# Convolution and spectral block on eight cores: all transposes of x1 in halves of 64 rows, and the inverse transform along w on 32 rows per product

## The chip, the cores and the metric

The kernel runs on all 8 cores of one Trainium2 chip, one image of the batch per core, and no core sends anything to another. A time is the device time of the slowest core in microseconds; a smaller one is better. The profile pages below are of core 5, the slowest of the profiled execution.

## The reference

The input x is 8 images of 32 channels of 512 x 512 in float32. Two layers follow each other, each with a group norm over 16 groups of 2 channels in front of it and the input added behind it.

```python
# layer 0: 3x3 convolution on int8-valued data, scales taken over the whole tensor
qx, sx = _quantize_per_tensor(_gn(x))       # s = max|t|, q = clip(round(t * 127 / s))
out = lax.conv_general_dilated(qx, qw, padding=((1, 1), (1, 1)))
x = x + out * (sx * sw / (127 * 127)) + bias
# layer 1: spectral convolution, 32 x 16 modes of a 2-d real transform of 512 x 512
xf = jnp.fft.rfft2(_gn(x), norm='ortho')
y = jnp.einsum('ijab,ejab->eiab', R, xf[:, :, ix, :16])
x = x + jnp.fft.irfft2(zeros.at[:, :, ix, :16].set(y), norm='ortho')
```

The maximum of the whole normalised tensor scales the quantisation, so each core has to read all 8 images before it can start on its own.

## The kernel before, in words

The code is written engine by engine by hand, with semaphores between them. SyncE (SP), ScalarE (ACT) and GpSimd (POOL) issue the transfers, each in its written order. A queue of the profile is q1 for SP's, q10 for ACT's and q0 for POOL's transfers; q8 and q14 fetch instructions.

**Stage 1, statistics.** 128 pairs of channels, 2 MB each, come in through `ring`. TensorE sums columns (L743), ScalarE sums and squares, VectorE takes maxima (L509).

**Stage 2, x1, the loop `for i in range(T + 20)` on each engine, with T = 32 chunks.** A chunk is 16 of the image's rows in all channels, 128 partitions x 2048 numbers, 1 MB. All loads of chunks are issued by SP (L274): 14 fit in `ring`, and each further one waits until an older chunk has been stored to `x1_scratch` (L334, POOL; 18 chunks are stored, 14 stay in `ring`). In its round i, TensorE does for chunk i-4 `turn_x1(.., 0)` and `turn_x1(.., 1)` (L807), `conv(i-2, 0)` (L789), then `turn_x1(.., 2)` and `turn_x1(.., 3)` (L802), `conv(i-2, 1)` (L789), and `along_w1(i-5)` (L821), the forward transform along w. VectorE quantises a chunk (L602, L607, L611, L616 to L620) and adds the two halves of a convolution to x (`combine`, L627). ScalarE scales half a chunk (L384), copies the turned chunk out of PSUM (`turned`, L397 and L395, two instructions a pair) and squares x1 (L405). The products of `conv` wait for VectorE's L627 of the chunk before it, and L627 waits for `conv`.

A transpose is a matrix product with a block of x1 as the stationary operand and the identity `id_s` as the moving one. For the first two blocks of 128 columns (v = 0, 1) the 128 rows are already turned in two halves of 64 rows, which stand in different row groups of TensorE and go to two banks of PSUM (L807, 16 instructions a chunk). The other two blocks (v = 2, 3) are turned whole (L802, 8 instructions a chunk).

In a program every product is two instructions, the weight load (PEld) and the matmul (PE); a float32 product that is no transpose is issued twice.

**Stage 3, the middle.** Rows are turned (L833), transformed along h (L843), combined (L852), normalised, multiplied with R (L905), turned (L922) and transformed back along h (L933). SP loads R (L290), the weights of the inverse transforms (L293 and L294) and then the stored chunks of x1 again (L308).

**Stage 4, the inverse along w.** For each chunk TensorE makes 4 products of 512 columns (L948). `rows_buf` holds for each chunk 128 rows, 32 for each group g of image rows; the weights `w_inverse_s`, 128 x 2048, hold a block of 32 x 512 on the diagonal and zeros elsewhere, so the product for g has 32 rows that count. VectorE adds it to x1 in two halves (L720), and ACT stores the chunk (L492). A chunk's two PSUM halves are `ps[n % 2]`, so TensorE waits with chunk n for VectorE's chunk n-2. The load of chunk n for n from 21 on waits for the store of chunk n-21.

Of the kernel before, what the change touches and what calls it, by code (L numbers as in the profile page):

```python
# [20 lines left out]
ACT = mybir.ActivationFunctionType  # L21
AXX = mybir.AxisListType.X

C = 32
HW = 512
# [12 lines left out]
def build(nc, x, xo, wt, bias, rt, eh, ew, gh, ei, ident, mean, gsel, bsel, comb, gsum, gbc, pavg, negm, out):  # L38
# [5 lines left out]
    XS = 14  # L44
# [3 lines left out]
    FC = NJ * HW  # L48
# [6 lines left out]
    with ctx:  # L55
        def sb(name, shape, dt=F32):
            return ctx.enter_context(nc.sbuf_tensor(name, shape, dt))
# [7 lines left out]
        area = sb("area", [128, 16384])  # L65
# [3 lines left out]
        rows_buf = sb("rows_buf", [128, 2 * FC])  # L69
# [4 lines left out]
        id_s = sb("id_s", [128, 128])  # L74
# [27 lines left out]
        ps = [ctx.enter_context(nc.psum_tensor(f"ps{k}", [128, 2048], F32)) for k in range(2)]  # L102


        def bank(k, p=128):
            return ps[k // 4][0:p, (k % 4) * 512:(k % 4 + 1) * 512]
# [12 lines left out]
        x1_turned = area[:, 2 * q_size + FC:2 * q_size + 3 * FC].rearrange("p (s v f) -> p s v f", s=2, v=4)  # L119
# [6 lines left out]
        r_size = KM * KM * C  # L126
        r_s = area[:, 0:r_size]
        v_turned_flat = area[:, r_size:r_size + 2 * FC]
        v_turned = v_turned_flat.rearrange("p (g c k) -> p g c k", g=8, c=C)
        w_inverse_s = area[:, r_size + 2 * FC:r_size + 3 * FC]  # L130
        tail = r_size + 3 * FC
        tmix = area[:, tail:tail + C * 2 * KM].rearrange("p (i o y) -> p i o y", i=C, o=2)
        h_inverse_s = area[:, tail + C * 2 * KM:tail + C * 2 * KM + HW]
# [6 lines left out]
        def xslot(k):  # L140
            return ring[:, k * FC:(k + 1) * FC]
# [19 lines left out]
        def order(n):  # L161
            return (KEPT + n) % T
# [184 lines left out]
        def _(act):  # L347
# [41 lines left out]
            def turned(t, pair):  # L389
                act.wait_ge(x1_transposed, 2 * t + pair + 1)  # L390
                if t >= 2 and pair == 0:
                    act.wait_ge(w_transform_done, t - 1)
                for k in range(2):
                    if pair:
                        last = act.activation(x1_turned[:, t % 2, 2 + k], bank(4 + k), ACT.Copy)  # L395
                        continue
                    last = act.activation(  # L397
                        x1_turned[:, t % 2, 0:2].rearrange("p v (g k m) -> p k (v g) m", g=4, k=2)[:, k],
                        bank(4 + k).rearrange("p (s m) -> p s m", m=64), ACT.Copy)
                last.then_inc(x1_transposed_copied, 1)  # L400

# [322 lines left out]
        def _(pe):  # L724
            mm = nc.tensor.matmul
# [42 lines left out]
            for n in range(3):  # L768
                last = nc.tensor.transpose(bank(0, NT)[:, 128 * n:128 * n + 128],
                                           stat[:, (n + 1) * NT:(n + 2) * NT], id_s[:])  # L770
# [24 lines left out]
            def turn_x1(t, v):  # L795
                if v == 0:
                    pe.wait_ge(x1_half_done, 2 * t + 2)
                if t or v:
                    pe.wait_ge(x1_transposed_copied, 2 * t + v // 2)
                for g in range(4):  # L800
                    if v >= 2:
                        last = nc.tensor.transpose(bank(4 + v % 2)[:, 128 * g:128 * g + 128],  # L802
                                                   xslot(t % XS)[:, g * HW + 128 * v:g * HW + 128 * v + 128], id_s[:])
                        continue
                    for k in range(2):
                        c0 = 256 * (v % 2) + 64 * g
                        last = nc.tensor.transpose(bank(4 + k)[:, c0:c0 + 64],  # L807
                                                   xslot(t % XS)[64 * k:64 * k + 64,
                                                                 g * HW + 128 * v:g * HW + 128 * v + 128],
                                                   id_s[64 * k:64 * k + 64, 64 * k:64 * k + 64])  # L810
                if v % 2:
                    last.then_inc(x1_transposed, 1)
# [88 lines left out]
            for n in range(4):  # L901
                for kk in range(4):
                    for j in range(4):
                        md = (4 * kk + j) * KM + 4 * n
                        last = mm(bank(n)[32 * j:32 * j + 32, 128 * kk:128 * kk + 128], x2[:, 4 * md:4 * md + 32],  # L905
                                  r_s[:, md * C:(md + 4) * C], start=True, stop=True)
                last.then_inc(mixed_done, 1)
            for n in range(4):
                pe.wait_ge((mixed_in_sbuf_scalar, mixed_in_sbuf_vector)[n % 2], n // 2 + 1)
                for kk in range(4):  # L910
                    last = nc.tensor.transpose(bank(4 + n)[:, 128 * kk:128 * kk + 128],
                                               rows_buf[:, HW * n + 128 * kk:HW * n + 128 * kk + 128], id_s[:])
# [5 lines left out]
            for o in range(2):  # L918
                for n in range(4):
                    for p in range(0, 128, 32):  # L920
                        v = (p // 32 + o) % 2
                        last = mm(bank(o)[p:p + 32, 128 * n:128 * n + 128],  # L922
                                  ymix[:, 4 * KM * n + 2 * KM * v:4 * KM * n + 2 * KM * v + 2 * KM], id_s[:],
                                  start=True, stop=True)
# [5 lines left out]
            for j in range(8):  # L930
                for c in range(4):
                    for q4 in range(4):
                        last = mm(bank(j)[32 * q4:32 * q4 + 32, 128 * c:128 * c + 128],  # L933
                                  tmix[:, 4 * j + c].rearrange("p o y -> p (o y)"),
                                  h_inverse_s[:, 128 * q4:128 * q4 + 128],
                                  start=True, stop=True)
# [6 lines left out]
            for n in range(T):  # L943
                if n >= 2:
                    pe.wait_ge(out_done, 2 * (n - 1))
                t = order(n)
                for g in range(4):
                    last = mm(ps[n % 2][:, HW * g:HW * g + HW], rows_buf[:, t * 4 * C:(t + 1) * 4 * C],  # L948
                              w_inverse_s[:, HW * g:HW * g + HW], start=True, stop=True)
                    if g % 2:  # L950
                        last.then_inc(inverse_done, 1)


def constants(NB):

    f = np.float64
    th = 2 * np.pi / HW
    p, j, w = np.arange(128), np.arange(NJ), np.arange(HW)
    k = np.arange(NS)
    hr = 16 * (p // 4)[:, None] + 4 * j[None, :] + (p % 4)[:, None]  # L960
    eh = np.zeros((128, NJ, 64))
    eh[:, :, :NK] = np.concatenate([np.cos(th * hr[..., None] * k), np.sin(th * hr[..., None] * k)], -1)
    eh = eh.reshape(128, NJ * 64)
    ky = np.arange(KM)
    a = th * w.reshape(4, 128).T[..., None] * ky
    ew = (np.concatenate([np.cos(a), np.sin(a)], -1) / HW).reshape(128, 4 * 2 * KM)
    kx = np.concatenate([np.arange(KM), -np.arange(1, KM + 1)])
    a = th * kx[:, None] * w.reshape(HW // 16, 4, 4).transpose(1, 0, 2).reshape(HW)
    gh = np.concatenate([np.cos(a), -np.sin(a), np.zeros((2 * 2 * KM, HW))])
    cy = np.where(ky == 0, 1.0, 2.0)[:, None] / HW  # L970
    a = th * ky[:, None] * w
    ei = np.kron(np.eye(4), np.concatenate([cy * np.cos(a), -cy * np.sin(a)]))
    t, r = np.arange(NB * NG), np.arange(128)
    gsel = (t[:, None] % NG) == (r[None, :] % C) // GC
    bsel = (t[:, None] // NG) == NB - 1
    same = ((r[:, None] % C) // GC) == ((r[None, :] % C) // GC)
    gsum = same
    gbc = same * (r[:, None] < C) / f(GC * HW)
    pavg = same * ((r[:, None] // C) == (r[None, :] // C)) / f(GC)
    comb = np.zeros((2, 64, 2, 2, KM, 2))  # L980
    for kk in range(KM):
        re0, im0 = ((0, kk, 1.0), (1, NS + kk, -1.0)), ((0, NS + kk, -1.0), (1, kk, -1.0))
        re1, im1 = ((0, kk + 1, 1.0), (1, NS + kk + 1, 1.0)), ((0, NS + kk + 1, 1.0), (1, kk + 1, -1.0))
        for half, re, im in ((0, re0, im0), (1, re1, im1)):
            for terms, sign, ri, v in ((re, 1.0, 0, 0), (im, 1.0, 0, 1), (im, -1.0, 1, 0), (re, 1.0, 1, 1)):
                for cs, row, a in terms:
                    comb[cs, row, half, ri, kk, v] = sign * a
    comb = comb.reshape(128, 128)
    return {n: np.ascontiguousarray(v, dtype=np.float32) for n, v in dict(
        eh=eh, ew=ew, gh=gh, ei=ei, ident=np.eye(128),  # L990
        mean=np.repeat(np.arange(128)[:, None] % C == 0, 128, 1), negm=np.full((128, C), -1.0 / (GC * HW * HW)),
        gsel=gsel, bsel=bsel, comb=comb, gsum=gsum, gbc=gbc, pavg=pavg).items()}
# [28 lines left out]
```

## Time and profile before

| | us |
|---|---|
| median of 3 runs | 1227.56 |
| lowest and highest | 1224.68 and 1236.5 |
| profiled execution, its time | 1226.45 |
| its span on core 5 | 1224.7 |
| spans of the 8 cores | 1213.0 to 1224.7 |

1.75 us of the profiled execution's time lie outside of the span. Stage 1 ends at about 822 us, stage 2 runs from 840 to 1046, stage 3 to 1083, stage 4 to the end. Times in the text are microseconds from the span's start.

### The profile page before, as it was taken

The numbers are of one execution on the slowest core, as the hardware profiler recorded it, in microseconds if no ns is written. First come the engines' busy times: TensorE is split into PE (matmuls) and PEld (weight loads), VectorE is DVE, ScalarE is ACT, GpSimd is POOL, SyncE is SP. The second block draws the span as 40 slices with busy tenths as digits, with TensorE's granted clock in tenths as the row PEclk, the third lists the DMA queues.
The fourth block names the chain that finished last, engine by engine and source line by source line (L and its number), as shares of the span: only waits on it lengthen the run. The fifth ranks groups of instructions, "written<-read, shape, count | busy, mean of one in ns | idle before, by whom it ended". The sixth has DMA issues, their size and how long they took to land.

```text
span 1224.7 us, 15576 instructions; the slowest of 8 cores (1213.0 to 1224.7 us)
## 1 busy us (share of the span) xinstructions
PE 875.4 (71%) x6567; PEld 303.6 (25%) x6567; DVE 836.3 (68%) x485; ACT 781.5 (64%) x909; POOL 17.3 (1%) x36
## 2 busy tenths in 40 slices
PE   4676666666676676766666766663999898799990
PEld 0111111111111111111111111111555555654440
DVE  2666687767666776667766677678988886257770
ACT  3767687777777777777767777784888888310000
POOL 2000000000000000000000000000100000000000
PEclk9999965555555555555555555566999999899995
DMA  9999999999999999999999999949999932689999
GB/s 277 328 330 340 338 333 339 337 338 333 339 338 331 339 338 319 339 341 329 340 337 332 335 334 335 336 151 324 330 323 323 328 98 70 187 292 323 328 364 335
DMA packets 53732, 380.55 MB, mean 311 GB/s; under 512 B 6464, under 2 KB 7712, under 8 KB 7840
## 3 DMA queue, kind: packets, MB, share of 16 engines
q1 hardware_dynamic: 46080, 327.06, 81.2%
q10 hardware_dynamic: 4608, 33.56, 7.6%
q0 software_dynamic: 2976, 18.95, 3.7%
q8 instruction: 52, 0.85, 0.3%
q14 instruction: 16, 0.13, 0.0%
HBM read 327.12 MB, written 52.43 MB: 310 GB/s over the span
## 4 chain that ended last, share of the span: by engine, by line
DMA 44%; PE 28%; SPq 10%; ACT 9%; DVE 4%; issue 2%; DVEq 0%; ACTq 0%
DMA ring<-in_x 44%; SPq L264 10%; PE ps L948 9%; PE ps L789 7%; ACT area L367 7%; PE ps L802 3%; PE ps L743 3%; PE ps L821 2%; PE ps L807 2%; ACT area L351 1%; PE ps L763 1%; DVE x L542 1%; DVE x L509 1%; PE ps L933 1%; DVE ring L627 1%
## 5 line engine op out<-in xcount | busy, mean ns | idle before, releaser
L509 DVE TENSOR_REDUCE x<-area 128x1 f32<-128x4096 f32 x126 | 556.7, 4420 | 251.6 <-ACT area L367 251.5
L743 PE MATMUL ps<-ring,negm_s 128*32 128x512 f32 x2048 | 482.1, 1035 | 156.4 <-DMA ring<-in_x 154.4
L367 ACT ACTIVATE area<-ring,x 128x4096 f32<-128x4096 f32 x126 | 467.3, 3709 | 11.6 <-DVE x L509 7.3
L351 ACT ACTIVATE area<-ps 128x512 f32<-128x512 f32 x128 | 76.3, 596 | 135.0 <-PE ps L743 134.7
L763 PE MATMUL ps<-partial_sums,mean_s 128*128 128x1 f32 x256 | 72.6, 353 | 116.2 <-ACT area L351 116.2
L743 PEld LDWEIGHTS ps<-ring,negm_s 128*32 128x32 f32 x2048 | 54.1, 138 | 373.8 <-DMA ring<-in_x 327.2
L763 PEld LDWEIGHTS ps<-partial_sums,mean_s 128*128 128x128 f32 x256 | 61.7, 300 | 334.8 <-ACT area L351 334.8
L948 PE MATMUL ps<-area,rows_buf 128*128 128x512 f32 x256 | 110.1, 592 | 0.9 <-DVE rows_buf L710 0.9
L789 PE MATMUL ps<-area,weights_q 128*32 128x512 bf16 x1533 | 99.4, 388 | 13.4 <-DVE area L618 4.6
L627 DVE SCALAR_TENSOR_TENSOR ring<-ps,sc,ring 128x1024 f32<-128x1024 f32 x64 | 80.7, 1282 | 19.4 <-PE ps L789 18.5
L720 DVE TENSOR_TENSOR ring<-ps,ring 128x1024 f32<-128x1024 f32 x50 | 61.2, 1224 | 26.3 <-PE ps L948 26.3
L357 ACT ACTIVATE x<-ps 128x1 f32<-128x1 f32 x128 | 21.9, 171 | 84.0 <-PE ps L763 84.0
L405 ACT ACTIVATE area<-ring,qtab 128x2048 bf16<-128x2048 f32 x32 | 64.2, 2007 | 0.0
L948 PEld LDWEIGHTS ps<-area,rows_buf 128*128 128x128 f32 x256 | 48.6, 190 | 61.9 <-issue 61.9
L789 PEld LDWEIGHTS ps<-area,weights_q 128*32 128x32 bf16 x1533 | 36.4, 97 | 54.6 <-issue 19.3
L384 ACT ACTIVATE area<-ring,qtab 128x1024 int16<-128x1024 f32 x32 | 39.8, 1251 | 13.3 <-DVE area L607 8.0
L397 ACT ACTIVATE area<-ps 128x512 f32<-128x512 f32 x64 | 34.8, 598 | 20.0 <-PE ps L807 20.0
L821 PE MATMUL ps<-area,ew_s 128*32 128x128 f32 x1024 | 37.2, 280 | 3.4 <-issue 3.4
L802 PE MATMUL ps<-id_s,ring 128*128 128x128 f32 x256 | 35.4, 281 | 4.0 <-ACT area L397 3.3
L395 ACT ACTIVATE area<-ps 128x512 f32<-128x512 f32 x64 | 34.7, 600 | 5.2 <-PE ps L802 5.0
L821 PEld LDWEIGHTS ps<-area,ew_s 128*32 128x32 f32 x1024 | 30.5, 113 | 11.1 <-issue 5.2
L802 PEld LDWEIGHTS ps<-id_s,ring 128*128 128x128 f32 x256 | 27.5, 141 | 16.2 <-ACT area L397 13.9
(137 smaller groups left out, 345.4 us busy)
## 6 DMA issues: line engine op xcount, KB each, us to landing
ring<-in_x SPq DMA_DIRECT2D x256, 1024.0 KB, 33.8
ring<-in_xo SPq DMA_DIRECT2D x32, 1024.0 KB, 30.9
out<-ring ACTq DMA_DIRECT2D x25, 1024.0 KB, 31.2
x_scratch<-ring POOLq DMA_DIRECT2D x18, 1024.0 KB, 19.8
ring<-x_scratch SPq DMA_DIRECT2D x11, 1024.0 KB, 15.6
area<-x_scratch SPq DMA_DIRECT2D x7, 1024.0 KB, 11.3
out<-area ACTq DMA_DIRECT2D x7, 1024.0 KB, 37.9
area<-in_rt SPq DMA_DIRECT2D x1, 4096.0 KB, 16.5
```

The lines of the kernel that those rows point to most:

```text
L264: sp.dma_start(gslot(n % NGS)[:, c * FC:(c + 1) * FC], x_chan[GC * n + c]).then_inc(group_landed[n % NGS][c], 16)
L351: act.activation(sum_scrap, bank(n % 4), ACT.Identity, accum_out=partial_sums[:, n:n + 1]).then_inc(group_partial_sums_done, 1)
L367: act.activation(squares_buf[:, n % 2], gslot(n % NGS), ACT.Square, bias=st(1, n), accum_out=st(2, n)).then_inc(squares_done, 1)
L405: act.activation(square_scrap, xslot(t % XS), ACT.Square, bias=qtab[:, 3:4], accum_out=square_sums[:, t:t + 1]).then_inc(x1_squares_done, 1)
L509: nc.vector.tensor_reduce(st(3, n), squares_buf[:, n % 2], AXX, ALU.max).then_inc(largest_square_done, 1)
L627: nc.vector.scalar_tensor_tensor(out=half, in0=ps[0][:, h * HF:(h + 1) * HF], scalar=col(26), in1=half, op0=ALU.mult, op1=ALU.add).then_in ...
L743: last = mm(bank(n % 4)[32 * g:32 * g + 32, :], negm_s[:], gslot(n % NGS)[:, j * HW:(j + 1) * HW], start=(j < 4), stop=(j >= 4))
L763: mm(bank(4 + n % 4)[:, 0:1], mean_s[:], partial_sums[:, n:n + 1], start=True, stop=True).then_inc(group_mean_done, 1)
L789: last = mm(ps[0][32 * cg:32 * cg + 32, HW * g:HW * g + HW], weights_q[:, (3 * a + dw) * C:(3 * a + dw + 1) * C], src[:, 1 + dw:1 + dw + H ...
L802: last = nc.tensor.transpose(bank(4 + v % 2)[:, 128 * g:128 * g + 128], xslot(t % XS)[:, g * HW + 128 * v:g * HW + 128 * v + 128], id_s[:])
L821: last = mm(ps[1][32 * g:32 * g + 32, 1024 + 128 * (t % 4):1024 + 128 * (t % 4) + 128], ew_s[:, 32 * v:32 * v + 32], x1_turned[:, t % 2, v ...
L948: last = mm(ps[n % 2][:, HW * g:HW * g + HW], rows_buf[:, t * 4 * C:(t + 1) * 4 * C], w_inverse_s[:, HW * g:HW * g + HW], start=True, stop ...
```

## The change

All four blocks of a chunk are turned in halves of 64 rows, so L802's 8 instructions of 128 columns become 16 of 64 columns, and ScalarE's two copies of the second pair write in the pattern of the first pair. In stage 4 the product for g takes rows 32g to 32g + 31 of `rows_buf` and of `w_inverse_s`. The 4 products of a chunk so stand in four row groups, and the weights shrink to 128 x 512: the transfer at L294 is 256 KB where it was 1 MB.

```diff
--- before.py
+++ after.py
@@ -127,7 +127,7 @@
         r_s = area[:, 0:r_size]
         v_turned_flat = area[:, r_size:r_size + 2 * FC]
         v_turned = v_turned_flat.rearrange("p (g c k) -> p g c k", g=8, c=C)
-        w_inverse_s = area[:, r_size + 2 * FC:r_size + 3 * FC]
+        w_inverse_s = area[:, r_size + 2 * FC:r_size + 2 * FC + HW]
         tail = r_size + 3 * FC
         tmix = area[:, tail:tail + C * 2 * KM].rearrange("p (i o y) -> p i o y", i=C, o=2)
         h_inverse_s = area[:, tail + C * 2 * KM:tail + C * 2 * KM + HW]
@@ -391,11 +391,9 @@
                 if t >= 2 and pair == 0:
                     act.wait_ge(w_transform_done, t - 1)
                 for k in range(2):
-                    if pair:
-                        last = act.activation(x1_turned[:, t % 2, 2 + k], bank(4 + k), ACT.Copy)
-                        continue
                     last = act.activation(
-                        x1_turned[:, t % 2, 0:2].rearrange("p v (g k m) -> p k (v g) m", g=4, k=2)[:, k],
+                        x1_turned[:, t % 2, 2 * pair:2 * pair + 2].rearrange(
+                            "p v (g k m) -> p k (v g) m", g=4, k=2)[:, k],
                         bank(4 + k).rearrange("p (s m) -> p s m", m=64), ACT.Copy)
                 last.then_inc(x1_transposed_copied, 1)
 
@@ -798,10 +796,6 @@
                 if t or v:
                     pe.wait_ge(x1_transposed_copied, 2 * t + v // 2)
                 for g in range(4):
-                    if v >= 2:
-                        last = nc.tensor.transpose(bank(4 + v % 2)[:, 128 * g:128 * g + 128],
-                                                   xslot(t % XS)[:, g * HW + 128 * v:g * HW + 128 * v + 128], id_s[:])
-                        continue
                     for k in range(2):
                         c0 = 256 * (v % 2) + 64 * g
                         last = nc.tensor.transpose(bank(4 + k)[:, c0:c0 + 64],
@@ -945,8 +939,8 @@
                     pe.wait_ge(out_done, 2 * (n - 1))
                 t = order(n)
                 for g in range(4):
-                    last = mm(ps[n % 2][:, HW * g:HW * g + HW], rows_buf[:, t * 4 * C:(t + 1) * 4 * C],
-                              w_inverse_s[:, HW * g:HW * g + HW], start=True, stop=True)
+                    last = mm(ps[n % 2][:, HW * g:HW * g + HW], rows_buf[32 * g:32 * g + 32, t * 4 * C:(t + 1) * 4 * C],
+                              w_inverse_s[32 * g:32 * g + 32, :], start=True, stop=True)
                     if g % 2:
                         last.then_inc(inverse_done, 1)
 
@@ -969,7 +963,7 @@
     gh = np.concatenate([np.cos(a), -np.sin(a), np.zeros((2 * 2 * KM, HW))])
     cy = np.where(ky == 0, 1.0, 2.0)[:, None] / HW
     a = th * ky[:, None] * w
-    ei = np.kron(np.eye(4), np.concatenate([cy * np.cos(a), -cy * np.sin(a)]))
+    ei = np.tile(np.concatenate([cy * np.cos(a), -cy * np.sin(a)]), (4, 1))
     t, r = np.arange(NB * NG), np.arange(128)
     gsel = (t[:, None] % NG) == (r[None, :] % C) // GC
     bsel = (t[:, None] // NG) == NB - 1
```

The order on the engines stays. TensorE in a round of stage 2, from `turn_x1(.., 2)` to `along_w1`; ps1 holds the turned blocks, ps0 the convolution, and the names in brackets are semaphores. Before:

```order
L802 MATMUL ps1<-id_s,ring 128x128 [waits x1_transposed_copied]
L802 MATMUL ps1<-id_s,ring 128x128 x3
L789 MATMUL ps0<-area,weights_q 32x512 [waits x1_half_done,quantised_done]
L789 MATMUL ps0<-area,weights_q 32x512 x23
L821 MATMUL ps1<-area,ew_s 32x128 [waits x1_transposed_copied]
L821 MATMUL ps1<-area,ew_s 32x128 x15
```

After, in the same place (L801 is the transpose, L787 the convolution, L815 the transform):

```order
L801 MATMUL ps1<-id_s,ring 128x64 [waits x1_transposed_copied]
L801 MATMUL ps1<-id_s,ring 128x64 x7
L787 MATMUL ps0<-area,weights_q 32x512 [waits x1_half_done,quantised_done]
L787 MATMUL ps0<-area,weights_q 32x512 x23
L815 MATMUL ps1<-area,ew_s 32x128 [waits x1_transposed_copied]
L815 MATMUL ps1<-area,ew_s 32x128 x15
```

The pair of transpose rows stands once for each of the two blocks: it held 1 + 3 transposes and holds 1 + 7. A round's products (each a weight load and a matmul, a product along w twice) grow from 48 + 16 + 8 + 32 = 104 to 48 + 16 + 16 + 32 = 112; the waits stay what they were.

## Rows read from the trace of the kernel before

**Rows 1.** The page, part 2: the span in 40 slices, clock and DMA busy in tenths

```profile
DVE  2666687767666776667766677678988886257770
PEclk9999965555555555555555555566999999899995
DMA  9999999999999999999999999949999932689999
```

**Rows 2.** Part 4: the chain that ended last, share of the span by line

```profile
DMA ring<-in_x 44%; SPq L264 10%; PE ps L948 9%; PE ps L789 7%; ACT area L367 7%; PE ps L802 3%; PE ps L743 3%; PE ps L821 2%; PE ps L807 2%; ACT area L351 1%; PE ps L763 1%; DVE x L542 1%; DVE x L509 1%; PE ps L933 1%; DVE ring L627 1%
```

**Rows 3.** Windows: stretch, length, busy us (instructions) per engine, clock, DMA share, GB/s

```profile
878.21:990.92 112.71, 101.67 (x1891) 63.00 (x1891) 99.12 (x116) 96.38 (x132) 7.08 (x13) 1.00 0.98 319
990.92:1034.00 43.08, 43.05 (x834) 27.44 (x836) 35.41 (x41) 37.82 (x54) 0.00 (x0) 1.00 0.01 3
1083.00:1224.70 141.70, 110.11 (x256) 48.56 (x256) 78.85 (x65) 0.00 (x0) 0.00 (x0) 0.91 0.96 326
```

**Rows 4.** Timeline of VectorE, one chunk at 1008 us and the next one's first instruction

```profile
1007.62 0.80 DVE L602 TENSOR_SCALAR area<-ring,qtab 128x1024 int16<-128x1024 f32 x1
...
1013.01 0.80 DVE L602 TENSOR_SCALAR area<-ring,qtab 128x1024 int16<-128x1024 f32 x1
```

**Rows 5.** The chain in order of time: a round of TensorE at 1018 us, and stage 2's end

```profile
1017.87 0.64 PE ps L807 x13
1018.51 1.41 PE ps L789 x22
1019.92 1.02 PE ps L802 x8
...
1022.36 0.87 PE ps L821 x32
...
1035.79 1.11 PE ps L802 x8
```

**Rows 6.** Timeline of TensorE's weight loads: starts after a gap that nothing of the profile explains

```profile
915.11 0.36 PEld L821 LDWEIGHTS ps<-area,ew_s 128*32 128x32 f32 x12 [0.78 <-issue]
...
922.74 0.27 PEld L807 LDWEIGHTS ps<-id_s,ring 64*128 64x128 f32 x6 [1.31 <-issue]
```

**Rows 7.** Windows from the end of one such gap to the end of the next

```profile
908.19:915.11 6.92, 6.42 (x127) 4.12 (x126) 6.37 (x7) 6.41 (x9) 0.55 (x1) 1.00 1.01 329
915.11:922.74 7.63, 6.46 (x128) 4.17 (x128) 6.69 (x9) 5.38 (x8) 1.09 (x2) 1.00 0.99 318
```

**Rows 8.** DMA queues of a window (packets, MB, share of 16 engines): 915.20 to 920.20, then 920.20 to 922.60, then 878.21 to 990.92

```profile
q1 hardware_dynamic: 110, 0.79, 56.6%
q0 software_dynamic: 115, 0.86, 40.7%
...
q8 instruction: 1, 0.02, 4.8%
...
q8 instruction: 15, 0.25, 1.1%
```

**Rows 9.** The chain in the middle; and a row of the list of transfers (count, size, us to landing)

```profile
1063.04 3.21 issue
1066.25 2.79 PE ps L905 x43
...
area<-in_ei SPq DMA_DIRECT2D x1, 1024.0 KB, 7.9
```

**Rows 10.** Windows at stage 4's start

```profile
1086.00:1090.00 4.00, 4.00 (x11) 1.76 (x10) 3.01 (x3) 0.00 (x0) 0.00 (x0) 1.00 0.48 174
1090.00:1094.00 4.00, 4.00 (x10) 1.71 (x9) 2.73 (x3) 0.00 (x0) 0.00 (x0) 1.00 0.79 326
```

**Rows 11.** Timeline of stage 4: first and last additions, first store

```profile
1083.63 26.85 PE L948 MATMUL ps<-area,rows_buf 128*128 128x512 f32 x62 [0.88 <-DVE rows_buf L710]
...
1088.60 20.94 ACTq L492 DMA_DIRECT2D out<-ring  x7
...
1193.78 1.22 DVE L720 TENSOR_TENSOR ring<-ps,ring 128x1024 f32<-128x1024 f32 x1 [0.42 <-PE ps L948]
```

## The prediction

> **What bounds the kernel now.** I read the busy digits and the chain first, then one stretch after the other. Of the DMA's 40 digits the first 26 are 9, one is 4 (the end of stage 1), five are 9 again, then come 3, 2, 6 and 8, and the last four are 9 [rows 1]; the chain's largest item is stage 1's loads, 44% [rows 2]. So there are three parts. Stage 1 is bound by transfers, and the change touches nothing in it. In stage 2's second half and in the middle the DMA is idle and engines set the pace. Stage 4's end is again a matter of transfers: the last addition starts at 1193.78 [rows 11], the span ends at 1224.7, and what lies between is stores that are queued.
>
> Stage 2 is the heart of the case, and it has two regimes. From 990.92 on TensorE is busy for 43.05 of 43.08 us with the DMA at 0.01 [rows 3]. That looks as if TensorE alone were the bound. But VectorE starts its L602 at 1007.62 and again at 1013.01, 5.39 us later [rows 4], and its instructions of a round fill that time. TensorE's round is 0.64 + 1.41 + 1.02 + 1.41 + 0.87 = 5.35 us [rows 5], with the convolution twice. Two engines have the same period within 0.04 us, and a faster TensorE finds VectorE in its way at once.
>
> Between 878.21 and 990.92 the DMA share is 0.98, and TensorE did 1891 matmuls [rows 3], which at 104 a round are 18.2 rounds of 6.20 us. No engine needs 6.20 us. What is lost are gaps of about a microsecond before some weight load, in the middle of a group, put down to "issue", nothing that the profile shows: 0.78 us at 915.11, 1.31 us at 922.74 [rows 6]. I asked for windows from one gap's end to the next one's: each holds 126 to 128 matmuls and as many weight loads [rows 7], 253 instructions or so, and with the few waits between them the count is always the same. The queue q8, kind "instruction", moved 15 packets, 0.25 MB, in the 112.71 us of the stretch [rows 8], one every 7.51 us, some 16.7 KB for some 256 instructions. So TensorE's instructions come in blocks by DMA, and a gap is the end of a block whose successor isn't there. The gap at 915.11 had ended, and from 915.20 to 920.20 the loads' queue and the stores' queue moved packets and q8 none; its packet came between 920.20 and 922.60 [rows 8], and the next gap ended at 922.74. The block was asked for when the one before it began, and needed 7 to 8 us because two full queues stood beside it. The block's work is shorter than that: 126.5/104 = 1.22 rounds of 5.35 us, 6.5 us. Hence a period of 7.5 us and a gap of 1.0.
>
> By the Trainium skill, page "Runtime: NRT & Kernel Launch", section "Instruction fetch mechanics", instructions are fetched in blocks of 256, the next while the current one is executed, and crossing a block's end is mostly hidden. The size agrees with the rows, the hiding doesn't in this stretch.
>
> **The change part by part.** *Transposes.* Eight of 128 columns cost 1.02 us, sixteen of 64 columns 0.64 us [rows 5], and the new ones have exactly the second form: 0.38 us less TensorE per round, 5.35 to 4.97. From 990.92 until VectorE has quantised its last chunk (about 1023) this is worth nothing, since VectorE's 5.39 us are next. After it come two rounds with a convolution, which TensorE sets, and two groups of transposes that are waited for (1.11 us for one of them [rows 5]): 4 x 0.38 = 1.5 us gained. Bounds 0 (ScalarE's copies are next) and 3.0, if the last group is at a lower clock and gains double. ScalarE's copies keep their length and count: nothing.
>
> *Instructions.* Each round has 8 products more, 16 instructions. As long as the blocks arrive every 7.51 us whatever TensorE does, the same 1891 matmuls are done by 990.92, but at 112 a round they are 16.9 rounds, not 18.2. The 1.30 rounds that are missing are made up at VectorE's 5.39 us: + 7.0 us. The DMA was full for about two blocks more ahead of 878.21 with rounds in progress; the same rate, 1.30/15 x 2 x 5.39, gives + 0.9. Together + 7.9. The bounds: + 3 if the stores, which come later now, leave the queues a little emptier and a block takes 7.2 us (0.3 x 15 blocks less), + 11 if the DMA stays full for two blocks longer at 7.5 in place of 1.13 x 5.39 = 6.1 us each. I take 7.9, the value of the row's own period.
>
> *The middle.* The transfer at L294 is 256 KB instead of 1 MB; it took 7.9 us, and at 319 GB/s [rows 3] 0.79 MB less is 2.5 us less in front of the two chunk loads behind it. In that time TensorE stands for 3.21 us in its L905 [rows 9], again "issue", so I take it for a block that waits for these transfers. The added instructions are 32 x 16 = 512 by then, two whole blocks, so the block ends where it did. Then 43 matmuls took 2.79 us where, at the stretch's full clock, some 1.3 would do. A gain between 0 (q8 isn't behind them) and 2.5 + 1.5 = 4.0; I take 1.5, since q8 had its turn beside full queues in stage 2 as well.
>
> *Stage 4.* 256 matmuls took 110.11 us [rows 3], 0.43 us each, 3.44 a chunk. In four row groups they can run side by side. The trace has no 32-row product of 512 columns; the nearest rows are L821, 32 in 0.87 us (27 ns each, four column groups, 128 columns), against 107 ns for a quarter of 0.43 us, a factor 4, and the half transposes, 0.04 us each against 0.13 for a whole one [rows 5]. VectorE needs 2 x 1.22 = 2.44 us a chunk [rows 11], so any factor over 1.41 makes it the pace. That would be 32 us if the stage were bound there. It isn't: from 1083 to the end the DMA is at 0.96 with 326 GB/s [rows 3], and 32 stores and 11 loads have to go through. What can be gained is its idle time at the start: 0.48 and 0.79 of the two windows up to 1094 [rows 10], 0.52 x 4 + 0.21 x 4 = 2.9 us, and a first store at 1088.60 [rows 11] that comes about 1.4 us sooner (the 1.72 us of half a chunk's products shrink to a quarter). The first is gained by half or so, as stores are issued every 2.5 instead of 3.4 us: 1.4 + 1.3 = 2.7 us. Bounds 0 and 4.3. Later stores find the same full DMA.
>
> By the Trainium skill, page "TensorE: Matmul & The Clock Gate", Part 3, four products of 32 rows and 512 columns ran 3.07 times as fast; that is over 1.41 too, and the sum stays.
>
> The sum: - 1.5 + 7.9 - 1.5 - 2.7 = + 2.2 us. Against the profiled execution's 1226.45 us that is 1228.7; it lies 1.1 us under the median of 1227.56, so the forecast is **1229.8 us**. Its own range, from the bounds that fall together easily, is 1223 to 1237.
>
> **The rivals.** *The gap is a fixed price.* If a block were asked for late, a shorter work would bring the request forward, and a block would cost its work plus 1.0 us: 4.97 + 1.0/1.13 = 5.86 us a round, 0.34 less than 6.20, - 6.2 us over 18.2 rounds. With the three gains 6.2 + 5.7 = 11.9: 1215.7 us. For it: the gaps differ little. Against it: 5 us without a q8 packet after each gap, where in an idle DMA the packet would come at once.
>
> *Fetching doesn't bind.* Rounds at VectorE's 5.39 us: 0.81 x 18.2 = 14.7 us less, with the other gains 20.4, 1207 us. This is what the skill's "mostly hidden" (page and section above) would give. Against it stand the 15 packets and their gaps.
>
> *The DMA stays full much longer.* This is the slower side. Loads of chunks wait for stores (L274), stores for L627, and L627 for TensorE. A round of 126.5/112 = 1.13 a block is 6.65 us, while the DMA needs 2.1 MB/0.319 = 6.6 us for a round's store and load. If it is still moving them when the remaining 9 rounds run, each block costs 7.51 in place of 6.1 us: eight blocks are + 11 us, 1241 us. It decides from six blocks on, 1238. For it: every store is later by up to 13 us. Against: the volume is fixed, and a full DMA ends it at the same time; only idle slots prolong it.
>
> *No overlap in the row groups.* Stage 4 stays at 3.44 us a chunk, its 2.7 us are lost: 1232.5, within the forecast's range.
>
> **How the numbers follow.** Forecast 0.65, fixed price 0.17, fetching doesn't bind 0.05, DMA full longer 0.10, no overlap 0.03. Both regimes of stage 2 are measured in the rows, and what I infer is only when a block is asked for, which is why the fixed price keeps a sixth. The range of 1215 to 1238 us takes in the forecast's, the fixed price and the lower part of the slow case. A measurement of this kernel can tell about 1%, 12.3 us, from no change. Faster by more than that (under 1215.3) are the fifth hundredth of the unbound fetch and half of the fixed price: 0.13. Slower (over 1239.8) is most of the slow case: 0.09. The rest, 0.78, is within 1%.
>
> **What the profile after would show.** Stage 2's transposes should read 0.64 us for 16 in both groups of a round. Between 880 and 990 the windows from gap to gap should still be 7.5 us long with 126 or so matmuls, the gaps grown from 1.0 to 1.9 us (7.5 less 1.13 x 4.97), and fewer than 17 rounds done. If the windows shrink to 6.6 us with gaps of 1 us, the price is fixed and I am wrong to the fast side. After the stores have ended VectorE should be without idle time and TensorE idle for 0.4 us a round. In the middle the 3.2 us before the second half of L905 should be shorter by one or two. In stage 4 L948's successor should be busy for far less of the time, VectorE back to back for the first 21 chunks, then waiting for loads, and the end should stand some 2 us nearer to the stage's start. The forecast fails most if the clock of 1.00 in that stretch [rows 1, 3] falls because of longer gaps; L905 shows a gap of 3.21 us with half the speed behind it [rows 9], and 1.9 us is under that.

## The result and the profile after

The changed kernel takes 1230.62 us (median of 20 runs, 1226.33 to 1233.78), the kernel before in the same runs 1226.35 us (20 runs). The ratio is 1.0028, 95% interval 1.0014 to 1.0041: 3.4 us slower. The forecast was 2.2 us slower, and no difference of over 1%.

The page of the profile after is of core 0. First the clock and DMA digits and the queue of instruction blocks, which answer to [rows 1, 8]:

```profile
PEclk9965565555555555555555555557989999887655
DMA  8999999999999999999999999959999902699999
q8 instruction: 54, 0.88, 0.3%
```

The q8 row of the whole execution has 54 packets; the added 512 instructions are two of them. Now the windows that answer to [rows 3]; here the full DMA's stretch is the one between two gap ends, 866.00 and 982.02:

```profile
866.00:982.02 116.02, 94.56 (x1893) 56.76 (x1893) 91.04 (x106) 89.44 (x122) 7.63 (x14) 0.94 0.99 320
990.00:1023.00 33.00, 31.96 (x712) 20.11 (x708) 32.31 (x39) 32.05 (x47) 0.00 (x0) 1.00 0.01 2
1087.40:1228.40 141.00, 52.20 (x256) 13.95 (x256) 73.26 (x64) 0.00 (x0) 0.00 (x0) 0.64 0.97 327
```

TensorE again did some 1890 matmuls in 15 blocks, as in [rows 3], in 7.73 us a block where it was 7.51. But these are 1893/112 = 16.9 rounds where the kernel before did 18.2. The 1.3 rounds that are missing are most of the loss: at VectorE's 5.39 us they are 7.0 us. The engine was less busy than before, 94.6 us of 116 against 101.7 of 112.7. The windows from one gap's end to the next one's, beside [rows 7]:

```profile
889.48:897.50 8.02, 7.19 (x126) 4.20 (x127) 4.57 (x6) 5.28 (x7) 0.00 (x0) 0.79 1.01 319
897.50:905.12 7.62, 5.74 (x126) 3.61 (x126) 6.90 (x9) 5.17 (x7) 1.09 (x2) 1.00 0.98 325
905.12:913.12 8.00, 5.85 (x128) 3.63 (x127) 6.34 (x9) 7.44 (x11) 0.54 (x1) 1.00 0.99 330
913.12:922.04 8.92, 7.55 (x128) 4.13 (x127) 5.45 (x7) 5.91 (x8) 0.55 (x1) 0.81 1.00 323
```

Each has the 126 to 128 matmuls of a block. The first three last 7.6 to 8.0 us where [rows 7] have 6.9 and 7.6; the fourth, with the granted clock at 0.81, lasts 8.9. In the second and third the work is 5.7 to 5.9 us where it was 6.4, and the gaps have taken what was saved. On the timeline of the weight loads they are twice those of [rows 6]:

```profile
905.12 0.38 PEld L801 LDWEIGHTS ps<-id_s,ring 64*128 64x128 f32 x9 [1.97 <-issue]
...
913.12 0.77 PEld L787 LDWEIGHTS ps<-area,weights_q 128*32 128x32 bf16 x19 [2.44 <-issue]
```

Once the DMA is idle, VectorE sets the round. Its L600 (L602 before) starts every 5.39 us as in [rows 4], while TensorE now has idle time (31.96 us busy of 33.00 in the window from 990):

```profile
1012.83 0.80 DVE L600 TENSOR_SCALAR area<-ring,qtab 128x1024 int16<-128x1024 f32 x1
...
1018.22 0.81 DVE L600 TENSOR_SCALAR area<-ring,qtab 128x1024 int16<-128x1024 f32 x1
...
1023.61 0.80 DVE L600 TENSOR_SCALAR area<-ring,qtab 128x1024 int16<-128x1024 f32 x1
```

In the middle two waits stand in the chain, at L899 (L905 before, [rows 9]) and at L927, the inverse along h:

```profile
1063.03 2.53 PE ps L899 x85
1065.56 2.28 issue
1067.84 2.77 PE ps L899 x43
...
1077.31 3.91 PE ps L927 x132
1081.21 1.65 issue
1082.87 3.71 PE ps L927 x124
```

Stage 4, beside [rows 11]: 8 matmuls of a chunk are done in 1.14 us, three times as fast as the 3.44 before, and VectorE adds without a pause until it waits for chunks to be loaded.

```profile
1091.80 1.14 PE L942 MATMUL ps<-area,rows_buf 32*128 32x512 f32 x8 [1.04 <-DVE ring L718]
...
1156.77 2.35 DVE L718 TENSOR_TENSOR ring<-ps,ring 128x1024 f32<-128x1024 f32 x2 [3.54 <-DMA ring<-x_scratch]
```

To compare kernels I cut each trace at instructions that all have, on each of the 8 cores, and take the mean over them: Q, from VectorE's first to its last quantising instruction; E, from there to the last product along w of stage 2; M, the middle, from there to the first product of stage 4; S, from there to the end. P is the mean time of a block of 256 TensorE instructions while the DMA is full, in windows of the same stretch; other cuts of the stretch move it by about 0.1 us.

| kernel | products a round | Q | E | M | S | P | ratio to before (95%) |
|---|---|---|---|---|---|---|---|
| before | 104 | 180.1 | 26.4 | 36.4 | 141.1 | 7.62 | |
| changed | 112 | 188.1 | 24.0 | 37.6 | 139.8 | 7.71 | 1.0028 (1.0014 to 1.0041) |
| e1 halves alone | 112 | 187.7 | 24.0 | 38.5 | 140.2 | 7.66 | 1.0054 (1.0035 to 1.0074) |
| e2 inverse alone | 104 | 176.9 | 26.7 | 36.8 | 138.7 | | 0.9982 (0.9965 to 1.0000) |
| e3 all whole | 96 | 172.5 | 28.1 | 37.1 | 140.2 | 7.63 | 0.9971 (0.9948 to 0.9993) |
| e4 whole up to 19 | 96, 112 | 172.4 | 24.3 | 40.3 | 137.9 | 7.62 | 0.9947 (0.9928 to 0.9967) |
| e5 before, small loads | 104 | 165.4 | 25.7 | 37.1 | 140.4 | 6.59 | |
| e6 changed, small loads | 112 | 166.7 | 23.8 | 36.6 | 138.0 | 6.07 | |
| e7 before and dummies | 112 | 188.5 | 27.2 | 36.4 | 140.2 | 7.65 | |
| e8 whole up to 23 | 96, 112 | 172.6 | 24.0 | 36.4 | 138.4 | | 0.9894 (0.9862 to 0.9925) |
| e9 the same, shifted | 96, 112 | 172.2 | 25.1 | 41.6 | 139.4 | | 0.9943 (0.9924 to 0.9961) |
| e10 as e8, again | 96, 112 | 172.0 | 23.8 | 37.3 | 139.6 | | 0.9910 (0.9892 to 0.9929) |

Single traces move by about 1 us in M and S, and Q of the unchanged stage 2 was 180.1 us in one chip's trace (before) and 176.9 in another's (e2). Compare therefore e1 to e4 with each other (one chip), e5 to e8, and e9 with e10; e5, e6 and e7 were each run once. e8's numbers are of cores 4 to 7 and e9's of cores 0 to 5, since in each trace two of the other cores stood at a lower clock.

**The gaps, counted.** I took every gap of over 0.6 us in TensorE's work while the DMA is full (868 to 978 us, all cores) and numbered TensorE's instructions from the trace's first, waits included. In before, changed, e1, e2 and e7 there are 397 such gaps, and each stands before instruction 187 or 188 of a group of 256. In before, changed, e1 and e7 a gap ended 0.7 to 1.4 us after a q8 packet of 16384 bytes had ended (tenth to ninetieth percentile), and the next packet started 5.1 to 5.3 us after instruction 187 (median). In e5 and e6, with idle time on the DMA (905 to 975 us), it started after 1.2 and 1.4 us, and there is no such gap. e3, whose blocks hold 7.3 us of work, has one. So a gap is the wait for a block, and with a full DMA its packet comes late.

A second measure needs no windows: from VectorE's first instruction on chunk 7 to that on chunk 23 a round took 6.26 us before, 6.72 in the changed kernel, 6.73 in e1, 6.75 in e7, 6.05 in e2 and 5.74 in e3. At 126.5 products a block that is 7.6 us a block in all of them but e2, where it is 7.4. Single cores lie between 7.2 and 7.9.

### The profile page after: what moved, and what is told of

It reads as the page before. It is cut to its first block, busy times and chain, and to the rows that moved or that the text cites. A ratio compares the mean times of both kernels' runs of the same rounds, so it can differ in the third digit from the quotient of the medians.

```text
span 1228.4 us, 16088 instructions; the slowest of 8 cores (1216.9 to 1228.4 us)
## 1 busy us (share of the span) xinstructions
PE 813.5 (66%) x6823; PEld 263.4 (21%) x6823; DVE 831.3 (68%) x485; ACT 780.5 (64%) x909; POOL 17.3 (1%) x36
## 4 chain that ended last, share of the span: by engine, by line
DMA 49%; PE 15%; DVE 9%; SPq 9%; ACT 9%; issue 4%; DVEq 0%; ACTq 0%
DMA ring<-in_x 44%; SPq L264 9%; ACT area L367 7%; PE ps L787 5%; DMA out<-ring 4%; PE ps L741 3%; PE ps L801 2%; DVE ring L718 2%; DVE ring L625 2%; PE ps L815 2%; DMA ring<-x_scratch 1%; ACT area L351 1%; PE ps L761 1%; DVE area L605 1%; DVE area L600 1%
## 5 line engine op out<-in xcount | busy, mean ns | idle before, releaser
L787 PE MATMUL ps<-area,weights_q 128*32 128x512 bf16 x1533 | 103.5, 401 | 18.7 <-issue 8.3
L942 PE MATMUL ps<-area,rows_buf 32*128 32x512 f32 x256 | 52.2, 883 | 29.3 <-DVE ring L718 24.1
L718 DVE TENSOR_TENSOR ring<-ps,ring 128x1024 f32<-128x1024 f32 x50 | 57.3, 1215 | 16.2 <-DMA ring<-x_scratch 14.1
L801 PE MATMUL ps<-id_s,ring 64*128 64x64 f32 x1024 | 48.6, 236 | 11.6 <-issue 7.3
L787 PEld LDWEIGHTS ps<-area,weights_q 128*32 128x32 bf16 x1533 | 37.3, 99 | 58.6 <-issue 24.3
L384 ACT ACTIVATE area<-ring,qtab 128x1024 int16<-128x1024 f32 x32 | 40.3, 1266 | 13.4 <-DVE area L605 8.0
L801 PEld LDWEIGHTS ps<-id_s,ring 64*128 64x128 f32 x1024 | 39.3, 145 | 33.2 <-issue 18.8
L815 PE MATMUL ps<-area,ew_s 128*32 128x128 f32 x1024 | 37.2, 283 | 7.3 <-issue 7.3
L815 PEld LDWEIGHTS ps<-area,ew_s 128*32 128x32 f32 x1024 | 30.7, 114 | 14.8 <-issue 9.0
L942 PEld LDWEIGHTS ps<-area,rows_buf 32*128 32x128 f32 x256 | 13.9, 248 | 66.3 <-DVE ring L718 50.9
L600 DVE TENSOR_SCALAR area<-ring,qtab 128x1024 int16<-128x1024 f32 x32 | 25.7, 804 | 0.1
```

What stands on the lines that cost most here:

```text
L718: nc.vector.tensor_tensor(half, ps[n % 2][:, h * HF:(h + 1) * HF], half, ALU.add).then_inc(out_done, 1)
L787: last = mm(ps[0][32 * cg:32 * cg + 32, HW * g:HW * g + HW], weights_q[:, (3 * a + dw) * C:(3 * a + dw + 1) * C], src[:, 1 + dw:1 + dw + H ...
L801: last = nc.tensor.transpose(bank(4 + k)[:, c0:c0 + 64], xslot(t % XS)[64 * k:64 * k + 64, g * HW + 128 * v:g * HW + 128 * v + 128], id_s[ ...
L815: last = mm(ps[1][32 * g:32 * g + 32, 1024 + 128 * (t % 4):1024 + 128 * (t % 4) + 128], ew_s[:, 32 * v:32 * v + 32], x1_turned[:, t % 2, v ...
```

## The experiments

**One part alone.** e1 is the changed kernel with the inverse of before, e2 the kernel before with the changed inverse:

```diff
--- e2 against before
-        w_inverse_s = area[:, r_size + 2 * FC:r_size + 3 * FC]
+        w_inverse_s = area[:, r_size + 2 * FC:r_size + 2 * FC + HW]
...
-                    last = mm(ps[n % 2][:, HW * g:HW * g + HW], rows_buf[:, t * 4 * C:(t + 1) * 4 * C],
-                              w_inverse_s[:, HW * g:HW * g + HW], start=True, stop=True)
+                    last = mm(ps[n % 2][:, HW * g:HW * g + HW], rows_buf[32 * g:32 * g + 32, t * 4 * C:(t + 1) * 4 * C],
+                              w_inverse_s[32 * g:32 * g + 32, :], start=True, stop=True)
```

> The kernel before with the transposes' half of the change alone: all blocks in halves of 64 rows, the inverse along w as it was. Theory A (a block of TensorE's instructions arrives every 7.6 us while the DMA is full, so 112 products a round are slower than 104): from VectorE's first to its last quantising instruction (mean over the cores) 188 us as in the changed kernel, 180 before; from there to the last product along w 24.3 us instead of 26.7; the whole 1.004 to 1.006 of before. Theory B (a gap is a fixed price of 1 us a block): 174 us in the first stretch, the whole 0.993.

> The kernel before with the inverse along w on 32 rows a product alone, and its weights in 256 KB. Stage 2 stays at 180 and 26.7 us. If stage 4 gains what the DMA was idle at its start, 1.4 us (what the two profiles differ by) to 2.7 us (my sum), the whole is 0.998 to 0.999 of before; if the smaller load shortens the middle as I forecast, 1.5 us more, 0.997. If the middle is set by where the instruction blocks end and not by that load, it stays within 1 us of before's 36.0 us from the last product along w of stage 2 to the first of stage 4.

The halves alone cost 0.54%, 6.5 us, and the inverse alone gains 0.18%, 2.2 us. The two sum to 4.3 us, the change measured 3.4; e2's interval reaches 1, so its gain alone is at the edge of what the runs can tell. e1's Q and E are the changed kernel's. e2's Q was expected at 180 us and came out at 176.9 with stage 2 unchanged, so on this one chip the halves cost 10.8 us in Q and give back 2.7 in E. e2's M is 36.8 us: the smaller transfer at L294 did not shorten it.

**Fewer products, more work.** e3 turns all four blocks whole; e4 does it for chunks 0 to 19 and has the changed inverse:

```diff
--- e3 against before (with "t < 20" in place of True, e4 against e2)
-                    if pair:
-                        last = act.activation(x1_turned[:, t % 2, 2 + k], bank(4 + k), ACT.Copy)
+                    if True:
+                        last = act.activation(x1_turned[:, t % 2, 2 * pair + k], bank(4 + k), ACT.Copy)
...
-                    if v >= 2:
+                    if True:
```

> The opposite of the change: all four blocks of a chunk are turned whole, 8 + 8 instructions a chunk, so 96 products a round and 5.73 us of TensorE work where before has 104 and 5.35. Inverse as before. Theory A: a block holds 1.32 rounds, 7.55 us of work, as much as it takes to arrive, so rounds of 5.77 us instead of 6.20 while the DMA is full (8 us less in 18 rounds), then 5.73 instead of 5.39 (3 us more with the first rounds): 175 to 177 us from the first to the last quantising, 28 us to the end of the stage, the whole 0.997 of before. Theory B: 5.73 + 1.0/1.32 = 6.49 us a round while the DMA is full, 188 us, the whole 1.008.

> Chunks 0 to 19 are turned whole, 20 to 31 in halves of 64 rows, and the inverse along w is that of the changed kernel. Theory A: few instructions while the DMA is full, little TensorE work afterwards: 172 to 174 us from the first to the last quantising, 24.3 us to the stage's end, 1.4 us less in stage 4: 0.990 to 0.992 of before, faster than both kernels. Theory B: 186 us in the first stretch, the whole 1.001.

e3 is the clearest answer. TensorE has 0.38 us more work in every round than before, and 0.76 more than in the changed kernel, and the kernel is faster than both: 0.9971. Its windows of a block, on its core 7:

```profile
871.30:878.47 7.17, 7.17 (x127) 4.46 (x129) 6.78 (x8) 6.59 (x11) 0.55 (x1) 1.00 1.01 320
878.47:885.79 7.32, 7.32 (x138) 5.07 (x130) 6.83 (x8) 6.58 (x9) 0.54 (x1) 1.00 0.99 321
885.79:893.76 7.97, 7.97 (x129) 4.87 (x128) 7.58 (x11) 7.46 (x11) 1.09 (x2) 1.00 0.97 337
```

A block takes as long as ever, but it is full of work now and holds 1.32 rounds. TensorE is busy throughout, so here its own work sets the block's time; that the time equals that of the other kernels shows only that blocks do not arrive later than this. A fixed price of a gap would have made this kernel 0.8% slower. e3's Q of 172.5 us is 2.5 under the expected 175 to 177, which had been counted from 180; from e2's 176.9 the gain is 4.4. e4's Q is what was expected, its whole is not (0.9947 where 0.990 to 0.992 was): its M is 3.5 us longer than e2's, which cost a third of the gain and asked for e8 and e9.

**Taking the full DMA away.** The loads of chunks 14 to 31 bring 256 of 2048 columns, so the rest of their input is left out, in the kernel before (e5) and in the changed one (e6):

```diff
-                sp.dma_start(xslot(t % XS), xo[t]).then_inc(chunk_landed[t % XS], 16)
+                part = slice(0, FC if t < XS else 256)
+                sp.dma_start(xslot(t % XS)[:, part], xo[t][:, part]).then_inc(chunk_landed[t % XS], 16)
```

> The kernel before, but the loads of chunks 14 to 31 bring only 256 of their 2048 columns (so most of their input is left out, and the result for them is of old data); every wait stays. The DMA then moves 1.2 MB a round instead of 2.1 and has idle time from about 870 us on. Theory A (blocks of instructions come late because the DMA is full): the gaps go, rounds take VectorE's 5.39 us, and first to last quantising is 167 to 170 us instead of 177 to 180. Theory B' (gaps belong to the end of a block whatever the DMA does): 177 to 180 stays.

> The changed kernel with the same small loads of chunks 14 to 31 (most of their input is left out). Theory A: the 8 us that the added instructions cost come from late blocks alone, so here they are gone: 167 to 170 us from first to last quantising, as with the kernel before under small loads, within 1 us, and 2 us less than there to the end of the stage. A rival: they come from the transposes or their copies themselves (writes of PSUM in halves, ScalarE's patterns) or from the count of instructions at TensorE's queue; then 8 us more than the other kernel remain.

Two windows of each, e5 first:

```profile
900.00:940.00 40.00, 40.00 (x800) 25.62 (x794) 39.20 (x47) 39.14 (x55) 3.82 (x7) 1.00 0.65 216
940.00:980.00 40.00, 40.00 (x764) 25.27 (x760) 39.12 (x47) 39.13 (x53) 0.00 (x0) 1.00 0.03 7
```

```profile
900.00:940.00 40.00, 38.94 (x866) 24.27 (x858) 39.12 (x48) 40.00 (x57) 3.82 (x7) 1.00 0.63 230
940.00:980.00 40.00, 37.18 (x828) 23.66 (x824) 39.20 (x46) 39.03 (x55) 0.00 (x0) 1.00 0.06 15
```

With the DMA at 0.65 VectorE is busy for 39.2 of 40 us in both, and that is the bound. The difference of 8 us between the kernels is down to 1.3 in Q, a little over the 1 us that was expected at most, and with E the changed kernel is ahead by 0.6. Both Qs are 0.3 to 1.6 us under the expected 167. So the transposes' form, their copies and the instructions at TensorE's own queue cost nothing that shows beside VectorE; the blocks' way through a full DMA does. The 1.3 us are most likely of the first rounds, where the DMA is still full with the first 14 loads (its share is 1.00 or 1.01 until 880 us in both).

**More products, more work.** e7 adds 8 small products a round to the kernel before:

```diff
+                if 4 <= i and i - 4 < T:
+                    for _ in range(8):
+                        mm(bank(7, 32)[:, 0:1], spare[:, 0:32], spare[:, 0:1], start=True, stop=True)
                 if 2 <= i and i - 2 < T:
                     conv(i - 2, 1)
```

> The kernel before with 8 more products a round of stage 2, of 32 weights and one column in bfloat16, in a bank that nobody reads: 16 more instructions a round as in the change, and TensorE's work goes up (by some 0.2 us) where the change takes it down. Theory A: windows from gap to gap stay 7.5 to 7.8 us, 188 to 191 us from first to last quantising where 177 to 180 are without the dummies. Theory B: their work and a gap's price per block, 5 to 6 us more, windows of 7.2 us or longer by work alone. A third reading, that the changed kernel's 8 us come from TensorE's clock, which fell four times a core in its stretch: here, with less idle time, the clock stays up and no more than 3 us are added.

Q is 188.5 us and P 7.65, as in the changed kernel, though TensorE has more work than before and not less. Its one run took 1220.59 us, where the kernel before has a median of 1212.06 on that chip. Three windows of its core 4:

```profile
883.17:891.25 8.08, 6.32 (x127) 4.53 (x127) 5.38 (x7) 5.17 (x7) 0.55 (x1) 1.00 0.96 329
891.25:898.85 7.60, 7.60 (x126) 5.27 (x125) 4.00 (x6) 5.78 (x8) 0.00 (x0) 0.78 1.01 342
898.85:906.09 7.24, 6.81 (x132) 4.45 (x131) 6.98 (x9) 6.84 (x11) 1.09 (x2) 1.00 0.98 320
```

The third reading, the clock, fails by its size: from 860 to 970 the cores' mean granted clock is 0.99 before, 0.96 in the changed kernel and 0.98 here, and Q has grown by all of the 8 us and not by 3. One core settles more. e7's core 1 had the full clock in that stretch, and its Q of 190.7 us is the longest of the eight:

```profile
860.00:970.00 110.00, 91.99 (x1779) 63.59 (x1775) 86.60 (x101) 84.12 (x115) 7.09 (x13) 1.00 0.99 325
```

**Where a block ends in the middle.** e8 is e4 with `t < 24`; e9 adds 64 of the small products in rounds 26 to 33; e10 is e8 again, beside e9:

```diff
--- e9 against e8
+                if 26 <= i < 34:
+                    for _ in range(8):
+                        mm(bank(7, 32)[:, 0:1], spare[:, 0:32], spare[:, 0:1], start=True, stop=True)
```

> As the hybrid that turns chunks 0 to 19 whole, but 0 to 23. The count of instructions ahead of stage 3 is then that of before less 256, one whole block, so blocks end at the same instructions as before in the middle; in the hybrid of 20 they end 128 instructions elsewhere, and the middle took 3.5 us more, with two more gaps in the products of the inverse along h. If the middle is set by where blocks end: 36.5 to 37.5 us from stage 2's last product to stage 4's first instead of 40.3, stage 2 as in the hybrid of 20 or 1 us more, 0.991 to 0.993 of before. If it is chance: 0.9947 as there.

> The hybrid that turns chunks 0 to 23 whole, with 64 products of 32 weights and one column in bfloat16 more, 8 in each of the last rounds of stage 2, in a bank that nobody reads. They add 128 instructions and under 2 us of TensorE work where VectorE sets the pace, and shift the ends of all later blocks by half a block, to where the hybrid of 20 has them. If the middle is set by where blocks end: 39 to 41 us from stage 2's last product to stage 4's first instead of 36.3; the whole 0.3% slower than the same kernel without them. If the hybrid of 20 was slow there by chance: 36 to 38 us.

> The hybrid that turns chunks 0 to 23 whole once more, unchanged, beside the shifted one on the same chip: 0.988 to 0.993 of before, stage 2 at 172 to 173 us from first to last quantising and 24.5 us to its end, the middle 36 to 37 us, stage 4 138 us.

e8's middle took 36.4 us and its whole 0.9894, a little better than expected on both. On the same chip e9 stands at 0.9943 and e10 at 0.9910, and the middle at 41.6 and 37.3 us, just over the 39 to 41 that were expected. The chain of e9, its core 0:

```profile
1040.77 0.79 PE ps L909 x21
1041.56 2.76 issue
1044.32 3.26 PE ps L909 x107
...
1054.26 2.16 PE ps L937 x68
1056.41 1.32 issue
1057.74 3.70 PE ps L937 x128
1061.44 2.77 issue
1064.21 1.97 PE ps L937 x60
```

and of e10, its core 7 (L905 and L933 are the same products):

```profile
1042.12 2.52 PE ps L905 x85
1044.64 2.22 issue
1046.86 2.20 PE ps L905 x43
...
1056.31 3.90 PE ps L933 x132
1060.22 0.55 issue
1060.77 3.71 PE ps L933 x124
```

With the shift a block ends twice in the inverse along h (L937), while stage 4's first chunks are being loaded, and TensorE waits 1.32 and 2.77 us there. L909 with its gap takes 6.8 us in e9 and 6.9 in e10; L937 takes 11.9 us where L933 takes 8.2. So the difference stands in the inverse along h, and nearly all of it in the gaps. e9 also has 1.3 us more in E, where its added products stand. e8 and e10, 1.06% and 0.90% faster than before, are the best kernels of the study and 1.2% to 1.3% faster than the change.

## Why the prediction was right, and where not

**The bound in stage 2.** The step that made the forecast was that blocks of TensorE's instructions arrive at a rate which a full DMA sets, so that instructions, and not TensorE's time, are what a round costs. It forecast + 7.9 us and the two profiles differ by + 8.1 in Q. That the sizes agree so well is partly luck, as on one chip e1 and e2 differ by 10.8. The runs show the mechanism from three sides: P is 7.62 to 7.71 us in six kernels, with gaps where the work in a block is 5.7 us (changed) or 6.4 (before) and without where it is 7.3 (e3); it falls to 6.59 and 6.07 when the DMA has idle time (e5, e6); and fewer instructions with more work are faster (e3). The rival of a fixed price is gone with e3 and P. Blocks were not equally fast everywhere, though: 7.4 us in e2 on another chip. "Fetching doesn't bind" is what e5 and e6 look like, so it holds with an idle DMA and not here. By the Trainium skill, page "Runtime: NRT & Kernel Launch", section "Instruction fetch mechanics", the crossing of a block's end is mostly hidden: the windows of e5 and e6 agree with that, those of the full DMA don't.

**Stage 2's end.** Forecast - 1.5 us, E went from 26.4 to 24.0, - 2.4. The mechanism was right (VectorE has nothing left to quantise, and only there TensorE's time counts), and the term was sized too low, within its bounds of 0 and 3.0.

**The middle.** Forecast - 1.5 us from a smaller transfer at L294; M went from 36.4 to 37.6. This step was wrong. The five traces with the load of 1 MB (before, e1, e3, e5, e7) have a mean of 37.1 us, and the changed kernel, e2, e6, e8 and e10, with the small load and blocks that end where they did, 36.9; no gain that stands out of the scatter of 1 us. The gap before the second half of L905's products was 2.28 us on core 0 where it had been 3.21 on core 5, but a second one of 1.65 us stood in L927. What does move the middle is which instruction a block ends at: e10 to e9, + 4.4 us for 128 instructions. I had seen that 512 added instructions leave the ends where they are, and that held. Why the changed kernel's own M is 1.2 us above before's isn't settled.

**Stage 4.** Forecast - 2.7 us. S went from 141.1 to 139.8, and the kernels with the new inverse, e9 aside, are at 138.8 as the mean, those with the old one at 140.4: - 1.3 to - 1.6. The mechanism was right. The row groups overlap: a chunk's products take 1.14 us where they took 3.44, 3.0 times less. By the Trainium skill, page "TensorE: Matmul & The Clock Gate", Part 3, it is 3.07 times for this shape, and the trace agrees. VectorE became the pace, and the transfers set the end all the same. As the mean of the cores the first store came 3.87 us after the first product instead of 4.97, and in the 12 us after the first product the DMA was idle for 1.1 us where it had been 3.1 (3.5 in e1 and 1.2 in e2). One of these windows, beside [rows 10]:

```profile
1091.00:1095.00 4.00, 2.08 (x16) 0.62 (x16) 4.00 (x4) 0.00 (x0) 0.00 (x0) 1.00 0.67 223
```

So some 2 us of idle time were gained and the stage became 1.4 us shorter; the term was sized too high by 1.3, within its bounds.

**The slower rival** didn't come: from 990.00 on the DMA share was 0.01, so it was not full for longer. **The clock.** I took it as steady in stage 2. It fell several times in the changed kernel, 0.94 over the stretch against 1.00 before. Each of the four falls on core 0 between 866 and 982 came about 1 us after a gap of 1.8 to 2.3 us had ended, though not every such gap was followed by one; so the reasoning that 1.9 us is under the 3.21 of L905's gap did not hold. The price is small: of 84 windows between two gaps on the eight cores the 11 with a lower clock lasted 8.4 us, the other 73 7.8, together under 1 us a core.

The sum of the steps as measured, + 8.1 - 2.4 + 1.2 - 1.4 = + 5.5 us, is more than the 3.4 us of the ratio; stage 1, which the change doesn't touch, ended 3 us earlier in the profiled execution. e1's and e2's ratios, + 6.5 and - 2.2 us, give 4.3. The forecast's total is closer than its terms: stage 2's end gave 0.9 us more than forecast, and the middle and stage 4 gave 2.7 and 1.3 us less.

## What to carry to other kernels

Where a stretch runs with a full DMA, count the instructions of an engine, divide by the block, and compare the time in which a block arrives with the time in which it is used up; if the first is longer, halving the work of an operation by doubling its instructions can be a loss. The sign is a gap before some weight load in the middle of a group, at an always equal count of instructions. The form of an operation may then differ by stretch: few large instructions while transfers run, many small ones once they have ended.

## What the runs showed of the hardware

TensorE's instructions come in blocks of 256 through the same DMA engines as the data: 15 packets of queue q8 in 112.7 us with 1891 weight loads and as many matmuls. Each gap in the full DMA's stretch stands at the same place of the 256 and ends about 1 us after a q8 packet. With two full queues beside it a block came every 7.6 to 7.7 us as the mean of the cores (7.4 in e2), whether its work was 5.7 or 6.4 us. 128 added instructions of almost no work, which moved the ends of the later blocks, made a kernel 4 to 5 us slower. And four products of 32 rows in four row groups ran in a third of the time that four of 128 rows take.
